# Two fp32r parts of x1, made by GpSimd, in place of one f32 product with the identity

## The diff under test

GpSimd splits x1 into `x1_hi` (x1 rounded to fp32r) and `x1_lo` (the rest), which lie where `H_hi` and `H_lo` lay: the first two chunks after the last turn of the recurrent result, the others after the first batch norm. `kept_rows` becomes two fp32r products with an fp32r identity. AHEAD goes from 4 to 6; two f32 filler products and a wait stand ahead of the fifth chunk, whose bank the second pass uses.

```diff
+        x1_parts = Space(nc, SB_START, 64 * KB)
+        x1_hi = x1_parts.tile("x1_hi", [128, B, D], F32R)
+        x1_lo = x1_parts.tile("x1_lo", [128, B, D], F32R)
...
+        ident_r = whole.tile("ident_r", [128, 128], F32R)
...
-        AHEAD = 4
+        AHEAD, LATE_BANK = 6, 4
+        SPLIT_FIRST = 2
...
+            pool.wait_ge(ident_made, 1)
+            nc.gpsimd.tensor_copy(ident_r[:, :], ident[:, :]).then_inc(ident_r_made, 1)
...
+            def split_kept(c):
+                here = batches_of(c)
+                pool.wait_ge(part_a, c + 1)
+                nc.gpsimd.tensor_copy(x1_hi[:, here, :], x1[:, here, :]).then_inc(x1_hi_out, 1)
+                pool.wait_ge(x1_hi_out, c + 1)
+                nc.gpsimd.tensor_tensor(x1_lo[:, here, :], x1[:, here, :], x1_hi[:, here, :].bitcast(F32),
+                                        ALU.subtract).then_inc(x1_lo_out, 1)
...
+            pool.wait_ge(hT_made, CHUNKS)
+            for c in range(SPLIT_FIRST):
+                split_kept(c)
+            pool.wait_ge(bn1_done, 1)
+            for c in range(SPLIT_FIRST, CHUNKS):
+                split_kept(c)
             pool.wait_ge(bn2_done, 1)
...
             def kept_rows(c):
-                nc.tensor.matmul(mix_bank[c % len(bank)][:, :], ident[:, :], x1[:, batches_of(c), :].rearrange("p b d -> p (b d)"),
-                                 start=True, stop=False)
+                pe.wait_ge(x1_lo_out, c + 1)
+                for n, part in enumerate((x1_hi, x1_lo)):
+                    nc.tensor.matmul(mix_bank[c % len(bank)][:, :], ident_r[:, :],
+                                     part[:, batches_of(c), :].rearrange("p b d -> p (b d)"), start=n == 0, stop=False)
...
+            pe.wait_ge(ident_r_made, 1)
             for c in range(AHEAD):
+                if c == LATE_BANK:
+                    pe_busy(mix_bank[len(bank) - 1], 2)
+                    pe.wait_ge(o_out, CHUNKS)
                 kept_rows(c)
```

More of the change, by code:

```diff
@@ L222, in build @@
             sem(n) for n in ("eps_made", "bn_root", "bn_step", "bn1_done", "bn2_done"))
+        ident_r_made, x1_hi_out, x1_lo_out = sem("ident_r_made"), sem("x1_hi_out"), sem("x1_lo_out")
         hsum_out, hT_made, res_out = sem("hsum_out"), sem("hT_made"), sem("res_out")
```

## The computation

```
# x1 = layernorm(x + gnn_lstm(x)), shape (64, 128, 128): batches, nodes, features
deg   = A_norm.sum(0) + A_norm.sum(1) - diagonal(A_norm)
A_hat = A_norm * dinv[:, None] * dinv[None, :]           # dinv = rsqrt(deg)
agg   = einsum('nm,bmd->bnd', A_hat, x1)
h     = relu(batchnorm(agg @ W1.T + b1, g1, be1))        # 256 hidden features
o     = batchnorm(h @ W2.T + b2, g2, be2)                # over all rows
out   = layernorm(x1 + o)                                # over features
```

## Baseline

| What | Value |
|---|---|
| Time, median of 3 runs | 443.07 us (442.27 to 443.78) |
| Profiled execution, its own time | 443.91 us |
| Its span | 442.0 us |
| Second pass, TensorE (L906), from and to | 377.45 to 405.2 us |
| Third pass, first transpose (L920) | 409.06 us |
| Last instruction of the chain on ScalarE | 438.84 us |
| TensorE busy, 415 to 421 us | 6.00 of 6.00 us |
| VectorE, ScalarE, GpSimd busy, 415 to 421 us | 4.80, 5.47, 4.14 us |
| GpSimd idle ahead of the third pass | 42.3 us |
| Granted TensorE clock, 376 to 433 us | 1.00 |

### Its profile

The page is one execution under the profiler, slowest core; times in us unless marked ns, Lnnn a source line. Parts: engine busy times, 40 slices in busy tenths (PEclk is TensorE's granted clock), DMA queues, the critical chain, the costliest instruction groups (busy, mean ns, idle before and its releaser), DMA issues.

```text
span 442.0 us, 6070 instructions
## 1 busy us (share of the span) xinstructions
PE 421.0 (95%) x2038; PEld 326.6 (74%) x2038; DVE 350.4 (79%) x784; ACT 309.0 (70%) x573; POOL 76.2 (17%) x156
## 2 busy tenths in 40 slices
PE   7899999998999999999999999999979999999992
PEld 6788888876778888999998888777856665444772
DVE  3359988899797797878787666899969997688886
ACT  3476677776686668576766555755689996884586
POOL 8000000000000000000000000224657750000662
PEclk8999999999999999999999999999999999999998
DMA  7410111200000000000000000001102310000255
GB/s 221 132 47 28 46 49 49 71 1 0 0 2 1 0 1 0 1 0 1 1 0 2 0 0 1 1 24 35 38 26 75 94 48 0 0 1 0 64 153 167
DMA packets 27144, 15.28 MB, mean 35 GB/s; under 512 B 1155, under 2 KB 26666, under 8 KB 27114
## 3 DMA queue, kind: packets, MB, share of 16 engines
q1 hardware_dynamic: 26306, 13.05, 10.2%
q0 software_dynamic: 736, 1.84, 1.3%
q10 hardware_dynamic: 72, 0.02, 0.0%
HBM read 10.70 MB, written 4.19 MB: 34 GB/s over the span
## 4 chain that ended last, share of the span: by engine, by line
PE 70%; ACT 13%; DVE 12%; issue 2%; DMA 1%; POOL 1%; DVEq 0%; ACTq 0%; POOLq 0%
PE bank L573 8%; PE bank L575 8%; PE bank L574 8%; PE bank L906 6%; PE bank L585 5%; PE bank L587 5%; PE bank L586 5%; ACT hid L963 4%; ACT x L791 3%; PE bank L368 3%; PE bank L363 3%; PE bank L357 3%; PE bank L374 3%; PE bank L920 3%; PE bank L910 2%
## 5 line engine op out<-in xcount | busy, mean ns | idle before, releaser
L626 ACT ACTIVATE gate<-bank,gate_bias 128x512 f32<-128x512 f32 (+1 forms) x182 | 114.5, 668 | 50.5 <-PE bank L587 50.5
L573 PE MATMUL bank<-H_hi,w_hi 128*128 128x512 f32 (+1 forms) x182 | 71.0, 390 | 2.9 <-ACT p_gate L415 1.3
L575 PE MATMUL bank<-H_hi,w_lo 128*128 128x512 f32 (+1 forms) x182 | 70.6, 388 | 0.0
L574 PE MATMUL bank<-H_lo,w_hi 128*128 128x512 f32 (+1 forms) x182 | 70.5, 388 | 0.0
L833 POOL TENSOR_TENSOR h_sum<-H_hi,H_lo 128x512 f32<-128x512 f32 x16 | 21.5, 1350 | 281.0 <-DVE H_lo L688 273.7
L656 DVE TENSOR_TENSOR cell_in<-gate,gate 128x512 f32<-128x512 f32 (+1 forms) x32 | 21.5, 671 | 35.9 <-ACT gate L626 35.9
L585 PE MATMUL bank<-state_hi,w_hi 128*128 128x512 f32 (+1 forms) x128 | 49.0, 383 | 0.3 <-DVE state_lo L688 0.3
L587 PE MATMUL bank<-state_hi,w_lo 128*128 128x512 f32 (+1 forms) x128 | 48.8, 381 | 0.0
L586 PE MATMUL bank<-state_lo,w_hi 128*128 128x512 f32 (+1 forms) x128 | 48.7, 381 | 0.0
L632 ACT ACTIVATE cell_tanh<-cell 128x512 f32<-128x512 f32 (+1 forms) x50 | 30.5, 610 | 19.9 <-DVE cell L666 18.1
L573 PEld LDWEIGHTS bank<-H_hi,w_hi 128*128 128x128 f32 x182 | 34.2, 188 | 10.7 <-ACT p_gate L415 1.7
(11 more groups left out here) (137 smaller groups left out, 853.4 us busy)
## 6 DMA issues: line engine op xcount, KB each, us to landing
xs<-in_x_dram SPq DMA_DIRECT2D x16, 256.0 KB, 2.8
xr<-in_x_dram SPq DMA_DIRECT2D x16, 256.0 KB, 2.8
out_dram<-normed SPq DMA_DIRECT2D x16, 256.0 KB, 2.3
w_nat<-in_L_gnn_Wih_dram POOLq DMA_DIRECT2D x3, 256.0 KB, 4.7
w_nat<-in_L_gnn_Whh_dram POOLq DMA_DIRECT2D x3, 256.0 KB, 4.8
w_nat<-in_L_gnn_Wih_dram SPq DMA_DIRECT2D x1, 256.0 KB, 3.9
w_nat<-in_L_gnn_W_dram POOLq DMA_DIRECT2D x2, 128.0 KB, 3.1
wg<-in_L_gnn_Wg_dram SPq DMA_DIRECT2D x2, 64.0 KB
```

Of the source, the lines that this page charges most:

```text
L573: nc.tensor.matmul(ps, w_hi[p - 1][0][:, g, :], in_hi, start=True, stop=False)
L574: nc.tensor.matmul(ps, w_hi[p - 1][0][:, g, :], in_lo, start=False, stop=False)
L575: last = nc.tensor.matmul(ps, w_lo[p - 1][0][:, g, :], in_hi, start=False, stop=step == 0)
L626: nc.scalar.activation(gate[x][g][:, 0:n], gate_bank_of(x, g)[:, 0:n], FUNCS[g], bias=gate_bias[:, j:j + 1]).then_inc(gates_out[x], 1)
```

## Forecast, written ahead of the run

The prediction took the wait for chunk c-2 to bound the last stage at 2.25 us a chunk; 4.0 lost, about 0.5 and 0.5 gained, start about 0.3, summed as 3.5 us slower: 446.6 us, range 444.3 to 448.6.

## Timing with the edit

Change in run time: +0.98%.

The changed kernel takes 447.44 us (median of 5 runs, 446.32 to 447.77); the kernel before, run beside it, 442.57 us. The ratio is 1.0098, 95% interval 1.0083 to 1.0114: slower by 3.7 to 5.0 us. The span of the profiled execution grew from 442.0 to 445.8 us.

A forecast was written before the change was run, and what follows sets the result against it.

The forecast's parts named there:

- TensorE bound the stage before, and the parts would gain some 3 us alone: Last stage: TensorE never rests; its product falls from 0.87 to about 0.48 us, which alone would gain some 3 us.
- The wait for chunk c-2 makes a loop of 4.5 us for two chunks: Last stage, AHEAD 6: transposes of chunk c+1 stand behind the wait; 2.9 + 0.1 + 0.48 + 1.05 = 4.5 us.
- Eight chunks lose 0.5 us each, 4.0 us: Last stage: chunks 3 to 10 take 2.25 us each instead of 1.75, losing 8 x 0.5 = 4.0 us.
- Start, first chunks and tail: Last stage: start moves about 0.3 us, chunks 1 and 2 gain about 0.5, tail after chunk 10 returns about 0.5.
- GpSimd's split adds only risk: Inside the second product: about 0.8 + 1.3 us a chunk, 29 us for 14 chunks, ending near the second batch norm.
- The other side: Last stage: chunks end early enough that the wait never binds, VectorE's pace, about 440.5 us; chance of faster 0.11.

## Looking back

### Why the prediction was right, and which terms were off

**The main cause.** The change made the kernel slower because AHEAD went from 4 to 6. With eight PSUM banks, the product that puts x1 of chunk c+6 into its bank then waits for the end of chunk c-2, and the transposes of chunk c+1 stand behind it in TensorE's queue. With AHEAD alone put back to 4 the changed kernel took 439.06 us instead of 447.44; the old kernel with AHEAD 6, and otherwise only the wait for a bank of the second pass, took 449.84 instead of 443.15.

**TensorE bound the stage before, and the parts would gain some 3 us alone: right in direction.** The prediction took 1.45 us a chunk on VectorE and ScalarE as the next bound. With the two products in place and AHEAD left at 4 the kernel gained 4.1 us over the old one (439.06 us beside 443.15), VectorE busy for 19.63 of 20 us and ScalarE for 18.70. The gain was under-sized: from chunk 0 to chunk 15 the stage ran at 20.75 / 15 = 1.38 us a chunk.

**The wait for chunk c-2 makes a loop of 4.5 us for two chunks: the mechanism was right, the size a little low.** The prediction added 2.9 (statistics of one chunk to the end of the chunk before it), 0.1, 0.48 and 1.05 us. The trace after shows 4.50 us between the statistics of odd chunks and 4.72 to 4.75 between those of even ones. A turn of 4.75 reads 3.03 from the statistics to the end of ScalarE's rows, 0.05 to TensorE's start, 0.57 for the pair of products, 1.05 for the transposes and 0.05 to the statistics. So the pair was mis-sized: 0.48 was twice the distance of fp32r products that follow each other without a break. Between transposes it takes 0.54 us even without a wait (410.18 to 410.72), and 0.57 after one.

The Trainium skill, in "PSUM — Partial Sum Buffer", section "Engine vs sequencer instructions", says that matrix products start and complete in program order. The trace agrees: eight banks were in use, chunks were loaded up to six ahead, and the next transposes still began only after the waiting product, at 431.20 behind 430.63.

**Eight chunks lose 0.5 us each, 4.0 us: this step failed in size.** It took the mean of both parities. Chunk 10, the last that waits, belongs to the even, slower series, in which ScalarE writes four rows for the chunk waited for. From chunk 2 to chunk 10 the statistics took 18.97 us instead of 14.02, a loss of 4.95.

**Start, first chunks and tail: right in direction.** Chunks 1 and 2 gained 0.63 us (0.5 was said). The tail from chunk 10 to 15 gave back 0.81 (0.5 was said), 6.60 us instead of 7.41. The first transposes came 1.24 us after the last step of the second batch norm began (408.13 to 409.37), instead of 0.79 (408.27 to 409.06): 0.45 us later, where 0.3 was said. The prediction's own terms do not add up to its sum: 4.0 less 0.5, less 0.5, plus 0.3 is 3.3 us and not 3.5, and the two durations it gave for the start, 4.6 and 4.0 us, differ by 0.6 and not 0.3. The measured terms, 4.95 less 0.63, less 0.81, plus 0.45, give 3.96 us. The profiled spans differ by 3.8 us, the medians by 4.9, as the profiled execution of the old kernel was slower than its median (443.91 us beside 442.57). The misses in the loop and in the tail have opposite signs, so it is partly luck that the sum came closer than the loop alone.

**GpSimd's split adds only risk: right.** With the split alone, read by nothing, the kernel took 442.90 us beside 443.15. In the changed kernel it ended at 403.3 us, 5.1 us before GpSimd's next work, and not near the second batch norm as said, since the rounding copy took 0.61 us where 0.8 was taken. The Trainium skill, in "SBUF — State Buffer", section "SBUF: two separate sides", says that GpSimd and VectorE share one pair of ports as an exclusive lock, held against VectorE's two-port modes or operations with two SBUF inputs. The trace agrees as far as it goes: VectorE's copy from PSUM, whose one large input is not in SBUF, took 749 ns with GpSimd busy on the split and 751 without.

**The other side.** The prediction's strongest way to a faster kernel was that chunks end early enough for the wait never to bind, at about 440.5 us. It did not happen with AHEAD 6; with two products and AHEAD 4 it is what the kernel does, at 439.06 us.

### What to carry to other kernels

In a ring of N banks, running A chunks ahead on an in-order engine means waiting for the chunk N-A behind the present one: what is gained in distance at the front is lost at the back. Before raising A, add up the loop once (statistics to the end of the chunk, release, refill, next product) and divide it by N-A; here 4.5 to 4.75 us over four, three and two chunks made a wait that never bound, one that bound a little, and one that cost more than the faster product gave (439.06, 440.85 and 447.44 us). When all engines of a stretch are partly idle after a change that makes one of them faster, look for such a loop in the waits, not for a slower instruction.

### What the runs showed of the hardware that was not expected

A pair of fp32r products of 512 columns that stands between transposes takes longer to the next instruction than the unbroken rate says, with a wait ahead of it or without. Three rows of the changed kernel show it without a wait:

```profile
410.18 0.47 PE L934 MATMUL bank<-x_hi,ident_r 128*128 128x512 f32 x1
...
410.49 0.39 PE L934 MATMUL bank<-x_lo,ident_r 128*128 128x512 f32 x1
...
410.72 1.05 PE L944 MATMUL bank<-ident,hid 128*128 128x128 f32 x8
```

That is 0.54 us from 410.18 to 410.72, where two of the steps of 0.24 us between unbroken fp32r products (300.47 to 300.71 in the kernel before) give 0.48; after a wait it is 0.57 (430.63 to 431.20). The granted clock is 1.00 in the stretch. For the one f32 product the wait counts for more: 0.97 us after one (424.25 to 425.22, old kernel with AHEAD 6) beside 0.87 without (415.31 to 416.18, old kernel). A refill of a bank that stands behind a wait is priced by the longer figure.
